# First softmax sums by one VectorE sum, and the second shift on GpSimd

### Which function is being tuned?

```python
sc = jax.nn.softmax(jnp.where(damb, scores, NEG), axis=-1)
sc = sc * smb * damb
distcum = jnp.cumsum(sc, axis=-1)
disttot = jnp.sum(sc, axis=-1, keepdims=True)
dist = jnp.sqrt(jnp.clip((disttot - distcum) * pos, 0.0, None))
te = jnp.clip(jnp.exp(dist * gamma), 1e-05, 100000.0)
scores = jnp.where(smb, scores * te, NEG)
scores = jax.nn.softmax(jnp.where(damb, scores, NEG), axis=-1)
att = jnp.einsum('bhqk,bhkd->bhqd', scores, v)
...
x = layernorm(query + att @ oW.T + ob)
x = layernorm(x + relu(x @ w1.T + b1) @ w2.T + b2)   # layers 0 and 2
```

### What does the change do?

The first softmax's sums are computed by one VectorE reduction over the 64 keys of each head, directly from the exponentials, in place of three halving additions on GpSimd and a reduction of the remaining 8 by VectorE. The first shift now waits for that reduction of the tile four back, where it waited for the first halving. The second shift (logits minus their maximum) is issued by GpSimd, after the decay factor, with the same operands; VectorE's list no longer has it.

```diff
@@ VectorE
-                after(dve, tree_step, over(n - TB, 1))
+                after(dve, den1_done, n + 1 - TB)
                 nc.vector.tensor_tensor(per_head(E[t][:, 0:H * S]), per_head(psS[t % 2][:]), over_keys(neg1[:, t]),
                                         ALU.add).then_inc(shift1_done, 1)
...
             def den1_of(i, layer, c, t):
-                dve.wait_ge(tree_step, over(tile_no(i, layer, c, t), 3))
-                nc.vector.tensor_reduce(den1[:, t], tree[2][:], AX_X, ALU.add).then_inc(den1_done, 1)
+                dve.wait_ge(exp1_done, tile_no(i, layer, c, t) + 1)
+                nc.vector.tensor_reduce(den1[:, t], per_head(E[t][:, 0:H * S]), AX_X, ALU.add).then_inc(den1_done, 1)
...
-            def shift2(i, layer, c, t):
-                dve.wait_ge(max2_done, tile_no(i, layer, c, t) + 1)
-                nc.vector.tensor_tensor(per_head(W[t][:]), per_head(W[t][:]), over_keys(neg2[:, t]), ALU.add).then_inc(shift2_done, 1)
...
                 stage(i, r, 2, max2)
-                stage(i, r, 2, shift2)
@@ GpSimd
-            def sums(k):
-                half = (32, 16, 8)[k]
-                def work(i, layer, c, t):
-                    n = tile_no(i, layer, c, t)
-                    if k == 0:
-                        pool.wait_ge(exp1_done, n + 1)
-                    after(pool, tree_step, n * 3 + k)
-                    if k == 2:
-                        after(pool, den1_done, n)
-                    src = per_head(E[t][:, 0:H * S]) if k == 0 else tree[k - 1][:]
-                    nc.gpsimd.tensor_tensor(tree[k][:], src[:, :, 0:half], src[:, :, half:2 * half], ALU.add).then_inc(tree_step, 1)
-                return work
...
+            def shift2(i, layer, c, t):
+                pool.wait_ge(max2_done, tile_no(i, layer, c, t) + 1)
+                nc.gpsimd.tensor_tensor(per_head(W[t][:]), per_head(W[t][:]), over_keys(neg2[:, t]), ALU.add).then_inc(shift2_done, 1)
...
                 stage(i, r, 2, distances)
-                stage(i, r, 1, sums(0))
-                stage(i, r, 1, sums(1))
-                stage(i, r, 1, sums(2))
                 stage(i, r, 1, decayed)
+                stage(i, r, 2, shift2)
```

More of the change, by code:

```diff
@@ L226, in build @@
         PT = [sb(f"PT{n}", [P, HP, P]) for n in range(2)]
-        tree = [sb(f"tree{n}", [P, H, n]) for n in (32, 16, 8)]
         neg1 = sb("neg1", [P, TB, H])
@@ L276, in build @@
         raw_done = sem("raw_done")
-        tree_step = sem("tree_step")
         den1_done = sem("den1_done")
@@ L732, in _ @@
             dve.wait_ge(setup_pool, KEEP_DONE)
-            def over(n, k):
-                return n * 3 + k
             def max1(i, layer, c, t):
```

### What does the profiler show before the change?

The page is one execution under the profiler, slowest core; times in us unless marked ns, Lnnn a source line. Parts: engine busy times, 40 slices in busy tenths (PEclk is TensorE's granted clock), DMA queues, the critical chain, the costliest instruction groups (busy, mean ns, idle before and its releaser), DMA issues.

```text
span 1267.3 us, 23594 instructions
## 1 busy us (share of the span) xinstructions
PE 1105.0 (87%) x6654; PEld 512.4 (40%) x6654; DVE 1100.3 (87%) x2041; ACT 1003.1 (79%) x1845; POOL 904.8 (71%) x993
## 2 busy tenths in 40 slices
PE   3677789999899989989898998989999998999866
PEld 3233344444444444444444444444443444444422
DVE  5676999989898998989899998989899898989561
ACT  2566888888888888888888888888887888888652
POOL 4655978877776877867777787777787687878260
PEclk8779999999999999999999999999999999999977
DMA  5000010100010000000000010001000001000000
GB/s 125 13 17 17 20 25 9 34 17 25 20 30 17 17 27 15 25 23 27 17 26 24 8 32 18 25 18 32 17 20 23 15 25 25 27 18 18 5 13 8
DMA packets 25112, 28.89 MB, mean 23 GB/s; under 512 B 10564, under 2 KB 12532, under 8 KB 25076
## 3 DMA queue, kind: packets, MB, share of 16 engines
q1 hardware_dynamic: 20424, 26.89, 7.9%
q10 hardware_dynamic: 4652, 1.57, 0.7%
HBM read 10.87 MB, written 4.98 MB: 13 GB/s over the span
## 4 chain that ended last, share of the span: by engine, by line
PE 31%; DVE 24%; issue 15%; ACT 14%; POOL 9%; DMA 4%; SPq 2%; DVEq 0%; POOLq 0%; ACTq 0%
POOL tree L928 7%; PE psJ L506 6%; DVE W L756 5%; PE psS L427 5%; DVE neg L777 4%; DVE W L773 4%; PE psJ L497 4%; ACT vx L627 3%; DMA xT<-in_x 3%; DVE E L748 3%; DVE neg L741 3%; PE psO L453 2%; PE psJ L470 2%; PE psT L382 2%; POOL W L943 2%
## 5 line engine op out<-in xcount | busy, mean ns | idle before, releaser
L928 POOL TENSOR_TENSOR tree<-tree 128x128 f32<-128x128 f32 (+1 forms) x384 | 306.6, 799 | 30.1
L936 POOL TENSOR_TENSOR W<-W,decay 128x512 f32<-128x512 f32 x192 | 243.8, 1270 | 75.1 <-DVE W L756 75.1
L756 DVE TENSOR_TENSOR_SCAN W<-E,keep 128x512 f32<-128x512 f32 x192 | 279.0, 1453 | 5.2 <-ACT E L578 5.2
L928 POOL TENSOR_TENSOR tree<-E 128x256 f32<-128x256 f32 x192 | 150.5, 784 | 157.9 <-ACT E L578 156.3
L943 POOL TENSOR_TENSOR W<-W,rden 128x512 f32<-128x512 f32 x192 | 200.1, 1042 | 50.2 <-DVE rden L766 47.1
L427 PE MATMUL psS<-kx,kh 128*64 128x512 f32 x768 | 214.6, 638 | 0.0
L578 ACT ACTIVATE E<-E 128x512 f32<-128x512 f32 x192 | 120.5, 628 | 68.2 <-DVE E L748 67.9
L589 ACT ACTIVATE W<-W,small 128x512 f32<-128x512 f32 x192 | 138.4, 721 | 38.1 <-POOL W L943 36.5
L382 PE MATMUL psT<-identf,W 128*128 128x128 f32 x768 | 124.9, 287 | 40.9 <-DVE W L781 40.9
L773 DVE SCALAR_TENSOR_TENSOR W<-psE,raw 128x512 f32<-128x512 f32 x192 | 130.7, 681 | 30.6 <-ACT psE L601 30.3
L453 PEld LDWEIGHTS psO<-vx,PT 128*64 128x64 f32 x3072 | 107.9, 140 | 112.7 <-issue 92.8
(11 more groups left out here) (105 smaller groups left out, 1630.6 us busy)
## 6 DMA issues: line engine op xcount, KB each, us to landing
kx<-kh SPq DMA_DIRECT2D x384, 32.0 KB, 1.9
xT<-in_ctx SPq DMA_DIRECT2D x16, 256.0 KB, 2.6
xT<-in_x SPq DMA_DIRECT2D x16, 256.0 KB, 2.6
out<-outT SPq DMA_DIRECT2D x16, 256.0 KB, 2.0
skew<-hidden ACTq DMA_DIRECT2D x1, 768.0 KB
hT<-skew ACTq DMA_DIRECT2D x2, 384.0 KB, 5.6
kx<-in_L_xattn_w SPq DMA_DIRECT2D x1, 512.0 KB, 4.2
w1T<-in_L_xattn_w SPq DMA_DIRECT2D x1, 512.0 KB, 5.7
```

The lines of the kernel that those rows point to most:

```text
L756: nc.vector.tensor_tensor_scan(W[t][:, ::-1], E[t][:, 1:H * S + 1][:, ::-1], keep[:, BMASK[layer]][:, ::-1], 0.0, ALU.add, ALU.mult).then_ ...
L928: nc.gpsimd.tensor_tensor(tree[k][:], src[:, :, 0:half], src[:, :, half:2 * half], ALU.add).then_inc(tree_step, 1)
L936: nc.gpsimd.tensor_tensor(W[t][:], W[t][:], decay[:, layer], ALU.mult).then_inc(decay_done, 1)
```

### How long did it take before?

| | |
|---|---|
| time, median of 3 runs (lowest to highest) | 1265.22 us (1264.64 to 1266.06) |
| profiled execution: its own time, its span | 1269.45 us, 1267.3 us |
| busy: TensorE, VectorE, ScalarE, GpSimd | 87%, 87%, 79%, 71% |
| chain that ended last: TensorE, VectorE, issue, ScalarE, GpSimd | 31%, 24%, 15%, 14%, 9% |
| GpSimd's three sums (line 928), mean of one | 0.78 us the first, 0.80 us the other two |
| GpSimd decay factor (line 936), distances (line 943) | 1.27 us, 1.04 us |
| VectorE last sum (762), logits (773), second maximum (777), second shift (781) | 0.21, 0.68, 0.69, 0.76 us |
| ScalarE log (589), root (595), raw copy (584), decay (601) | 0.72, 0.63, 0.57, 0.60 us |
| start of log to start of decay, summed over the 12 tiles of the round from 642 to 714 us | 32.8 us |

### Faster or slower?

The kernel now needs 25.6% more time.

The changed kernel takes 1589.43 us (median of 4 runs, 1588.18 to 1591.63) against 1265.43 us before: a ratio of 1.2563, 95% interval 1.2541 to 1.2584. The profiled execution has a span of 1586.5 us against 1267.3 us, 319 us more.

What follows compares the result with a forecast made beforehand. A ring closed by GpSimd's program order was to bound the kernel: 71 us plus 11 us of ScalarE surplus make 82 us a round against 72, about 160 us more over 16 rounds; 1425 us, 8 in 10 between 1375 and 1460 us.

Steps and rivals of the forecast that it cites:

- the ring: GpSimd's program order chains second shift to next tile's distances, so tiles cannot overlap; one bare turn 5.9 us.
- pieces outside GpSimd: ScalarE and VectorE parts of one turn: log to decay 1.75 us, decay 0.6, logits 0.7, second maximum 0.75 with hop.
- Log to decay: ScalarE, start of the log to start of the decay with nothing else between: 1.75 us.
- ScalarE's other jobs: Jobs such as value copies between log and decay: 11.8 us surplus a round, under 1 us of it waiting.
- Decay to the end of the second maximum: ScalarE to VectorE: decay 0.6 us, logits 0.7 us, second maximum 0.75 us with its hop.
- two GpSimd passes of 1.04 us: Second shift and next distances on GpSimd, priced like line 943; with the two hops around them about 2.1 us.
- The forecast for the ring alone: Whole kernel: rounds of 82 us, 10 us more than 72; 16 rounds add about 160 us, giving 1425 us.
- The rival: Missed slack leaves VectorE setting the pace with 0.2 us less a tile, about 1228 us; chance of faster 0.03.
- The sum on VectorE: VectorE's small last sum, 0.21 us, becomes a full one like line 777, 0.69 us.

### Why was the prediction wrong in size and right in cause?

**The main cause holds, and it is the order on GpSimd.** The prediction said that the second shift of a tile, placed on GpSimd ahead of the next tile's distances, closes a ring: distances, log, root, raw copy, decay, logits, second maximum, second shift, next distances. With the ring, one tile's chain cannot overlap the next one's, and the step is the length of that chain. The trace after shows the ring link by link: over the whole kernel GpSimd waits 669 us for the second maximum, ScalarE's log 465 us for the distances, VectorE's logits 295 us for the decay, while no engine is over 76% busy. With the distances put ahead of the second shift on GpSimd and all else as in the change, the kernel took 1261.84 us in place of 1589.43 us. With the shift moved alone it took 1631.73 us, with the sums moved alone 1278.55 us.

**The direction and the pieces outside GpSimd were right.** Log to decay with no other ScalarE job between (called bare here) was forecast at 1.75 us and measured 1.76 us; with ScalarE's other jobs it was 31.3 us a round against 32.8 us taken from the trace before. Decay to the end of the second maximum was forecast at 2.05 us and measured 2.05 us (decay from 841.84 us, end of the maximum 843.89 us).

**The step that failed is the price of the two GpSimd passes: "two GpSimd passes of 1.04 us".** They took 1.54 us (second shift) and 1.32 us (distances) on average, 2.86 us in place of 2.08, which is 0.78 us a tile or 150 us over 192 tiles. Added to the forecast 1425 us that gives 1575 us, within 15 us of what was measured. The 1.04 us were read from a pass that, before, hardly ever met VectorE's scan: one of the 192 distances overlapped a scan, and none took longer than 1.046 us. In the ring the shift starts when the second maximum ends, and that is also when VectorE turns to the scan. One then holds the other up: in 172 of 191 turns (one tile's way through the ring) one of the two passes behind a maximum takes 1.04 us and the other about 1.9 us. With VectorE's scan moved behind the two passes, they took 1.04 and 1.05 us, a bare turn fell from 6.87 us to 5.96 us, the length that the prediction had summed (5.9 us), and the kernel took 1475.09 us. In that trace VectorE reaches its logits late in some turns, by 49 us in all; without that the time would be 1475 - 49 = 1426 us, an estimate. The forecast for the ring alone was 1425 us; that the two come within 1 us is in part chance.

The Trainium skill states this in "SBUF — State Buffer", section "Who interferes with whom": a VectorE instruction with two inputs in SBUF contends with a GpSimd instruction that reads SBUF. By the section "SBUF: two separate sides" of the same page of the Trainium skill, whichever of the two starts first holds the shared pair of ports for the whole instruction, and the other is blocked. The trace agrees: the scan reads two SBUF tensors and took 1.21 us alone and 1.92 us behind the shift, while sums and maxima, with one SBUF tensor or none, kept their 0.67 to 0.69 us beside GpSimd's passes. In two turns of the changed kernel the held-up GpSimd pass ended 0.83 and 0.84 us after the scan, less than its own 1.04 us, so some 0.2 us of it was not blocked.

**The signs were in the trace before.** The scan averaged 1.45 us with a fastest of 1.21 us, the second shift on VectorE 0.76 us with a fastest of 0.69 and a slowest of 1.25 us, and GpSimd's first halving ranged from 0.72 to 1.70 us. From the trace before (shortest/median/longest ns, first and last start):

```profile
L756 DVE TENSOR_TENSOR_SCAN W<-E,keep x192: 1209/1476/1878, 38.8 to 1227.9; 128x512 f32<-128x512 f32 x192
...
L781 DVE TENSOR_TENSOR W<-W,neg x192: 691/693/1252, 48.6 to 1236.2; 128x512 f32<-128x512 f32 x192
...
L928 POOL TENSOR_TENSOR tree<-E x192: 718/729/1703, 38.9 to 1227.3; 128x256 f32<-128x256 f32 x192
...
L943 POOL TENSOR_TENSOR W<-W,rden x192: 1041/1042/1046, 42.8 to 1231.6; 128x512 f32<-128x512 f32 x192
```

The spread was the mark of being held up: with GpSimd's halvings replaced by the VectorE sum and the second shift left on VectorE, the scan averaged 1.22 us and the second shift 0.69 us, near their shortest times here. The prediction took means and asked neither for the spread nor for what runs beside the pass at its new place.

**The rival, about 1228 us if VectorE went on setting the pace, fell with the ring in place, and is not reached without it either.** With the ring opened the kernel took 1261.84 us, 0.6% less than the 1268.57 us of the kernel before on the same chip, although VectorE is only 81% busy there: its busy time fell by 79 us (1100.3 to 1021.7 us), the kernel's by 7 us. That a relief of VectorE goes over into time was assumed. Already before the change VectorE was not alone near full: in the round from 642 to 714 us it was busy for 67.5 of 72.0 us, and TensorE for 66.1 us. With the ring opened TensorE is 86% busy and makes up 41% of the chain that ended last; which of its waits holds the end was not tried.

**The sum on VectorE was priced on its own row only.** Its extra 0.46 us a tile would have made 0.46 x 192 = 88 us on a full VectorE; moved alone it cost 10 us. Without GpSimd's halvings the scan fell from 1.45 to 1.22 us (45 us) and the second shift on VectorE from 0.76 to 0.69 us (12 us), so that VectorE's busy time grew by 17 us only (1100.3 to 1117.4 us).

**What stays open.** With the scan moved, the kernel still lies 15 us above the upper end of what was expected of it (1460 us). VectorE's late logits, 49 us in that run, are more than enough for it; the first maximum's wait for scores grew from 52 to 172 us there, and how much of the lateness is due to this wait was not measured on its own.

### What carries over to other kernels?

Before moving an operation to an engine with room, follow its chain from the new place back to itself: if it waits for the end of a tile's chain and stands in program order ahead of the start of the next tile's chain, the whole chain becomes the step, however idle the engines are. Put the early link of the next tile ahead of the late link of this one; here that swap alone was worth 328 us. Price the moved pass by what runs beside it at its new place, and look at the fastest and slowest of a group, not at its mean.

### What did the runs show of the hardware that was not expected?

- Three instructions can queue behind one another across the two engines: in the changed kernel GpSimd's shift started at 837.09 us and ran 1.04 us, VectorE's scan, started 0.21 us later, took 1.92 us, and GpSimd's distances, started at 838.09 us, took 1.96 us. Alone they take 1.04, 1.21 and 1.04 us there.
- GpSimd's last two halvings averaged 0.80 us before and 0.42 us with only the second shift moved, with the same shapes and the same code; the fastest before was 0.32 us. About half of their price before was thus not their own work.
- The same meeting of shift and scan is free outside the ring: with the distances put first the second shift averaged 1.61 us, more than in the changed kernel, in a kernel 328 us faster.
